# Moving one block's value projection, the flag's norms, the magnitude sums and the weight turns in an adaLN layer

## The chip, the cores and the metric

One core of one Trainium2 chip runs the whole layer in one launch. The metric is the device time of that launch in microseconds, as the median of several runs.

## The reference

The layer takes x (2 x 1024 x 256), a condition c (2 x 256) and the weights, all in float32, and computes:

```
sa, ca, ga, sb, cb, gb = (silu(c) @ wmod), six rows of 256 for each batch
ga, gb = their sign times max(|.|, 0.25)
h = layernorm(x) * (1 + ca) + sa
q, k, v = h @ wq.T, h @ wk.T, h @ wv.T          # 16 heads of 16; 8 heads of keys and values
x = x + ga * (softmax(q k / 4) v) @ wo.T
h = layernorm(x) * (1 + cb) + sb
gate, up = split(bf16(h) @ ternary(w_gate_up).T)  # 2 x 1024 hidden columns, weights in groups of 64
x = x + gb * rms_norm(silu(gate) * up) @ ternary(w_proj).T
```

`ternary` rounds a group of 64 weights to -1, 0 or 1 times the mean of the group's magnitudes.

## The kernel before

The 2048 rows are four blocks of 512 (`BLOCKS`), two for each batch. The kernel has these stages:

- **Projections** (`for i in range(BLOCKS)` on each engine). TensorE turns the normed rows of a block (`turn_x`, into `xt_ps`), ScalarE scales and shifts them into `h_bufs[i % 2]` (`modulate`; the two buffers are `h_t` and `attn_t`), and TensorE projects three groups: two of q and one of k (L837). For each group ScalarE writes a float16 copy and a bf16 square (L691, L694), VectorE writes the rest that the float16 copy left (`split_low`, L1329), and SP stores the parts to a scratch in HBM, from where q and k are loaded again in the layout of the scores. Then TensorE sums the squares of q by head (L851), multiplies the values (L857, eight tile products of two, each a float32 product that the trace shows as two instructions), and in between sums the squares of k (`norms_of_k`, L812). ScalarE copies the values to `v_all` (L698).
- **The flag.** VectorE reads the largest norms (`largest_norms`, L1323), and from the norms of all blocks `make_flag` works out whether the scores are small enough for the plain path. Its row is turned on TensorE (L877) and becomes the number `flag` (L1345). TensorE, VectorE and SP load it and branch; with these inputs they take the plain path. Ahead of the branch TensorE also turns the gated output weights (`wo_turned`, L872), which ScalarE copies to `wo_g` (L704), and runs three products without a use (`REST_FLAG`, L880).
- **Magnitude sums.** `sum_magnitudes(r, groups)` on VectorE adds up the magnitudes of half of the gate or up weights (1024 of 2048 columns of `w_bf[:, r]`, L1350). There are four such halves, all in the last block of the projections. `w_bf[:, r]` is written by GpSimd (`stage_free`).
- **Attention blocks.** Each of the four blocks has 32 units (8 tiles of keys for each of four quads of heads). In unit u TensorE makes two pairs of scores (`scores`, L913), ScalarE takes the exponentials (L715), and TensorE weighs the values of unit u - 2 (`weigh`, L926, `LAG` = 2) into `pv_ps`. In block 0 three banks of PSUM take the scores in turn, later two. When a quad is complete VectorE takes it out of `pv_ps` (`take_quad`, at units 9, 17, 25 and one unit into the next block); the next quad's first weighing waits for its transpose (L1508).
- **Side work of block 0.** Blocks 1 to 3 carry the feed-forward of the block before them. Block 0 carries the preparation instead, at units that are written out by hand (`AT_...`): VectorE quantises the weights (`quantise`, `scales`), TensorE spreads the gate (`spread_gate`, unit 6, L889), turns the largest weight sums (`turn_top`, unit 22, L996), spreads bounds (`spread_bounds`, unit 24) and turns the ternary weights (`turn_weights`, units 21, 23, 25, 27, 29, 31; L1015, L1022). All of these write one bank, `misc_ps`: a use begins when VectorE has emptied the one before it (`misc_start`, `misc_free`), and the uses are numbered (`FIRST_GATE`, `FIRST_TOP`, `FIRST_BOUNDS`, `FIRST_W`). VectorE's copies of the turned weights are L1640 and L1643, its copy of the gate L1626, at unit 12. `make_scales` at unit 26 is some twenty small steps on VectorE.
- **The end.** The feed-forward of the last block runs by itself (`last_block`).

Each engine runs its own program in order; only semaphores tie them together.

Of the kernel before, what the change touches and what calls it, by code (L numbers as in the profile page):

```python
# [37 lines left out]
P = 128  # L38
HEAD_DIM = 16
# [45 lines left out]
def adaln_layer(nc, x, wq, wk, wv, wo, w_gate_up, w_proj, cond, wmod, out):  # L85
# [26 lines left out]
    with ExitStack() as ctx:  # L112
# [104 lines left out]
        h_bufs = [h_t, attn_t]  # L217
# [63 lines left out]
        v_copied = sem("v_copied")  # L281
        split_made = sem("split_made")
# [88 lines left out]
        AT_GATE, AT_GATE_COPY = 6, 12  # L371
        AT_TOP, AT_BOUNDS, AT_MAKE = 22, 24, 26
# [4 lines left out]
        AT_W = (21, 23, 25, 27, 29, 31)  # L377
# [7 lines left out]
        REST_WEIGHTS, REST_FLAG, REST_LN2, REST_H2 = 14, 3, 21, 4  # L385
# [9 lines left out]
        NORM_SQUARED = (NORM_FREE / NORM_SLACK) ** 2  # L395

# [255 lines left out]
        def _(act):  # L652
# [17 lines left out]
            def modulate(i):  # L670

                for c in range(KC):
                    act.wait_ge(x_turned, KC * i + c + 1)
                    if i >= 2 and c == 0:
                        act.wait_ge(projected, 4 * (i - 1))
                    nc.scalar.activation(h_bufs[i % 2][:, c, :], xt_ps[:, c, :], ACT.Identity,
# [5 lines left out]
            for i in range(BLOCKS):  # L682
                e, b = i % 2, i // 2
                for grp in range(3):
# [3 lines left out]
                    act.wait_ge(projected, 4 * i + grp + 1)  # L688
# [6 lines left out]
                act.wait_ge(projected, 4 * i + 4)  # L695
# [66 lines left out]
        def _(pe):  # L762
# [56 lines left out]
            for i in range(BLOCKS):  # L819
                for grp in range(3):  # L820
# [12 lines left out]
                    for c in range(KC):  # L833
# [3 lines left out]
                        ins = mm(dst, lhs, h_bufs[i % 2][:, c, :], start=(c == 0), stop=(c == KC - 1))  # L837
# [15 lines left out]
                if i:  # L853
                    pe.wait_ge(v_copied, i)
                for t in range(QT):
                    for c in range(KC):
                        ins = mm(v_ps[:, t * P:(t + 1) * P], h_bufs[i % 2][:, c, t * P:(t + 1) * P], wv_t[:, c, :],  # L857
                                 start=(c == 0), stop=(c == KC - 1))
# [35 lines left out]
            def scores(i, u, p, wide):  # L894
# [9 lines left out]
                elif 2 * u + p >= 3:  # L904
                    pe.wait_ge(probs_made, 2 * u + p - 2)
# [831 lines left out]
```

## Time and profile before

| | us |
|---|---|
| median of 3 runs | 411.43 (411.39 to 413.3) |
| the profiled execution's own time | 411.15 |
| its span in the trace | 409.3 |
| TensorE products busy | 388.2 (95%) |
| ScalarE busy | 307.6 (75%) |
| VectorE busy | 288.9 (71%) |
| mean granted TensorE clock | 0.983 |

The span is the time from the first to the last instruction of the profiled execution. Busy shares are means over all stages. The granted clock is given as a share of 2.4 GHz; 0.5 is 1.2 GHz. In a timeline, one line is a run of equal instructions (xN), with the start of the first, the busy time of all, and in brackets the idle time of the engine ahead of it and what ended it.

### The profile page before, as it was taken

How to read it: one execution, taken by the hardware profiler on the slowest of the kernel's cores; microseconds unless marked ns; L12 is line 12 of the kernel's file. 1: busy time of each engine (PE TensorE's matmuls, PEld its weight loads, DVE VectorE, ACT ScalarE, POOL GpSimd, SP SyncE). 2: the span in 40 equal slices, each digit the busy share in tenths (PEclk: the TensorE clock that was granted, in tenths of full speed). 3: DMA queues.
4: the chain of work that ended last, by engine and by line, in shares of the span. 5: the costliest groups of instructions: out<-in, count | busy, mean ns of one | idle time of the engine just before them, and what ended most of it. 6: DMA issues, size and time to landing. Idle time of an engine off the chain costs nothing.

```text
span 409.3 us, 7352 instructions
## 1 busy us (share of the span) xinstructions
PE 388.2 (95%) x2752; PEld 170.1 (42%) x2752; DVE 288.9 (71%) x689; ACT 307.6 (75%) x385; POOL 88.2 (22%) x128
## 2 busy tenths in 40 slices
PE   7999979999999999999999999999999999999994
PEld 7665522113232344443323443433324434346463
DVE  4977879995526667668666676676656756768995
ACT  2546489999988978878979788789797887841760
POOL 3044000000000044343100442432004425310330
PEclk9999989999999999999999999999999999999995
DMA  7944963000000202020300000002000000000001
GB/s 245 358 157 148 276 157 121 0 21 21 1 21 0 60 0 60 2 58 2 111 0 21 2 21 2 19 2 71 2 0 2 2 0 2 2 26 2 26 3 54
DMA packets 17799, 21.23 MB, mean 52 GB/s; under 512 B 2016, under 2 KB 15072, under 8 KB 17760
## 3 DMA queue, kind: packets, MB, share of 16 engines
q1 hardware_dynamic: 16480, 18.62, 15.0%
q0 software_dynamic: 480, 1.57, 1.1%
q10 hardware_dynamic: 800, 0.53, 0.4%
q8 instruction: 24, 0.39, 0.4%
q14 instruction: 15, 0.12, 0.1%
HBM read 13.90 MB, written 6.82 MB: 51 GB/s over the span
## 4 chain that ended last, share of the span: by engine, by line
PE 74%; ACT 11%; DVE 8%; issue 4%; DMA 2%; SPq 0%; DVEq 0%; ACTq 0%
PE pv L926 23%; PE scores L913 12%; PE ffn L966 12%; ACT probs L715 10%; PE ffn L980 6%; PE scores L837 4%; PE scores L1119 2%; PE ffn L857 2%; PE pv L837 2%; DMA w_gu_t<-in_L_attn_wv_dram 2%; PE misc L943 1%; PE ffn L943 1%; PE ffn L1131 1%; PE misc L1131 1%; PE pv L1076 1%
## 5 line engine op out<-in xcount | busy, mean ns | idle before, releaser
L715 ACT ACTIVATE probs<-scores 128x1024 f32<-128x1024 f32 x235 | 229.6, 1040 | 34.6 <-PE scores L913 34.1
L926 PE MATMUL pv<-probs,v_all 128*32 128x512 f32 x1024 | 137.5, 609 | 1.1 <-DVE pv_squares L1508 0.5
L913 PE MATMUL scores<-q_wide_op,k_wide_op 48*128 48x512 f16 x470 | 81.9, 386 | 6.3 <-ACT probs L715 4.0
L913 PEld LDWEIGHTS scores<-q_wide_op,k_wide_op 48*128 48x128 f16 x470 | 19.7, 93 | 92.9 <-ACT probs L715 63.6
L1549 DVE SCALAR_TENSOR_TENSOR w_neg<-w_pos,ffn 128x256 f32<-128x256 f32 x48 | 20.2, 421 | 45.8 <-ACT w_pos L719 45.5
L966 PE MATMUL ffn<-w_stage,w_gu_t 128*128 128x256 f16 x384 | 50.2, 274 | 1.4 <-DVE w_stage L1271 0.8
L966 PEld LDWEIGHTS ffn<-w_stage,w_gu_t 128*128 128x128 bf16 x384 | 33.7, 97 | 38.0 <-issue 33.0
L624 POOL TENSOR_TENSOR w_neg<-w_pos 128x256 f32<-128x256 f32 x42 | 27.4, 653 | 85.1 <-DVE w_pos L1552 85.1
L621 POOL TENSOR_TENSOR w_neg<-w_pos 128x256 f32<-128x256 f32 x6 | 4.0, 668 | 160.1 <-DVE w_pos L1552 107.5
L926 PEld LDWEIGHTS pv<-probs,v_all 128*32 128x32 f32 x1024 | 20.3, 108 | 40.1 <-issue 34.4
L1271 DVE TENSOR_TENSOR w_neg<-w_pos,w_neg 128x256 f16<-128x256 f32 x48 | 34.4, 716 | 1.6
L625 POOL TENSOR_TENSOR w_neg<-w_neg 128x256 f32<-128x256 f32 x42 | 33.1, 787 | 3.3
L980 PE MATMUL ffn<-w_pr_t,w_neg 128*128 128x256 bf16 x192 | 29.0, 274 | 0.0
L719 ACT ACTIVATE w_pos<-ffn,tanh_scale 128x256 f32<-128x256 f32 x48 | 22.9, 476 | 7.6 <-PE ffn L966 7.6
L1552 DVE SCALAR_TENSOR_TENSOR w_pos<-w_neg,hid_scale,ffn 128x256 f32<-128x256 f32 x48 | 23.1, 481 | 1.7
L715 ACT ACTIVATE probs<-ffn 128x1024 f32<-128x1024 f32 x21 | 23.3, 1111 | 0.6 <-PE ffn L913 0.6
L980 PEld LDWEIGHTS ffn<-w_pr_t,w_neg 128*128 128x128 f16 x192 | 16.9, 98 | 6.2 <-issue 2.0
L1508 DVE STREAM_TRANSPOSE pv_squares<-pv 128x512 f32<-128x512 f32 x16 | 11.4, 711 | 10.9 <-PE pv L926 10.7
L1119 PE MATMUL scores<-w_stage,w_gu_t 128*128 128x512 f16 x64 | 15.2, 380 | 1.0 <-DVE probs L1687 1.0
L1270 DVE CAST w_neg<-w_pos 128x256 f16<-128x256 f32 x48 | 14.1, 294 | 1.7
L768 PE MATMUL pv<-ident 128*128 128x128 f32 x78 | 11.6, 319 | 1.6 <-POOL ident L564 1.6
L768 PEld LDWEIGHTS pv<-ident 128*128 128x128 f32 x78 | 11.4, 234 | 1.6 <-POOL ident L564 1.6
(227 smaller groups left out, 436.6 us busy)
## 6 DMA issues: line engine op xcount, KB each, us to landing
q_wide_op<-q_scratch SPq DMA_DIRECT2D x32, 96.0 KB, 2.3
k_wide_op<-k_scratch SPq DMA_DIRECT2D x16, 192.0 KB, 3.6
x_sb<-_attn_hidden_states_dram SPq DMA_DIRECT2D x4, 512.0 KB, 8.6
w_stage<-in_L_ffn_w_gate_up_dram SPq DMA_DIRECT2D x2, 1024.0 KB, 14.0
q_scratch<-probs SPq DMA_DIRECT2D x8, 256.0 KB, 2.7
out_dram<-w_stage POOLq DMA_DIRECT2D x6, 256.0 KB, 2.7
w_bf<-in_L_wmod_dram SPq DMA_DIRECT2D x1, 1024.0 KB, 9.2
q_scratch<-probs SPq DMA_DIRECT2D x8, 128.0 KB, 3.2
```

What stands on the lines that cost most here:

```text
L624: steps.then(nc.gpsimd.tensor_tensor(hid_sq, hid[:, s % 2, :], hid[:, s % 2, :], ALU.mult))
L625: nc.gpsimd.tensor_tensor(sq_sum[:, half, :], sq_sum[:, half, :], hid_sq, ALU.add).then_inc(hid_squared, 1)
L715: nc.scalar.activation(probs[:, u % RING, p], scores_bank(i, u, p)[:], ACT.Exp).then_inc(probs_made, 1)
L768: mm(pv_ps[:, 0:P], ident[:], ident[:], start=True, stop=True)
L837: ins = mm(dst, lhs, h_bufs[i % 2][:, c, :], start=(c == 0), stop=(c == KC - 1))
L913: ins = mm(scores_bank(i, u, p)[:, e, :], k_op[rows, 2 * g + p, kt * P:(kt + 1) * P], q_op[rows, i % 2, 2 * g + p, :], start=True, stop=True)
L926: ins = mm(pv_ps[32 * h:32 * h + 32, :], v_all[:, i // 2, g, kt, h // 2, :], probs[:, u % RING, h // 2, h % 2, :], start=(kt == 0), stop=( ...
L966: ins = mm(gu_ps[:, gu, :], w_gu_t[:, c, gu * H + hc * P:gu * H + (hc + 1) * P], h2[:, c, part, half * HALF:(half + 1) * HALF], start=(c = ...
L980: ins = mm(pj_ps[:, t, :], hid_parts[:, s % 2, part, t * P:(t + 1) * P], w_pr_t[:, hc, :], start=(hc == 0 and part == 0 and t == 0), stop= ...
L1119: ins = mm(scores_ps[s % 2][:, gu, :], w_gu_t[:, c, gu * H + s * P:gu * H + (s + 1) * P], h2[:, c, part, :], start=((c, part) == first), s ...
L1271: v.tensor_tensor(parts[1], src, parts[0], ALU.subtract).then_inc(signal, 1)
L1552: v.scalar_tensor_tensor(hid[:, k, :], silu_g, hid_scale[:], gu_ps[:, 1, :], ALU.mult, ALU.mult).then_inc(hid_made, 1)
```

## The change

- The value products of block 2 (`LATE_VALUES`) leave the projections. TensorE makes them in the first attention block, a tile of 128 rows after the scores of each of units 1, 3, 5 and 7 (`value_tile`), into `misc_ps`; VectorE copies them to `v_all` at unit 9 (`copy_values`), where ScalarE copied them before. `products_until(i)` counts the signals of the groups and values that remain.
- In block 2 the norm product of k follows that of q directly; in block 3 it comes ahead of the values.
- In block 3's k ScalarE squares first and copies second (`last_k_high`).
- The flag's row is turned ahead of the output weights, the three products without a use go, and the wait for ScalarE's copies of the output weights moves to unit 1 of attention.
- One of the four magnitude sums moves to block 2, one behind the first split of block 3; two stay at the start of block 3.
- The gate's spread moves from unit 6 to unit 10, the turn of the top from 22 to 23, the bounds from 24 to 25, and the weight turns from units 21, 23, 25, 27, 29, 31 to 22, 24, 26, 28, 30, 31.
- The path for large scores, not taken here, uses `attn_t` in place of `h_t`, since `h_t` is still to be read by the value tiles.

```diff
-        h_bufs = [h_t, attn_t]
+        h_bufs = [h_t, attn_t, h_t, attn_t]
...
-        FIRST_GATE, FIRST_TOP, FIRST_BOUNDS = 0, 2, 4
-        FIRST_W = (1, 3, 5, 6, 7, 8)
-        MISC0 = 3 + W_TURNS
+        FIRST_VALUES, FIRST_GATE, FIRST_TOP, FIRST_BOUNDS = (0,), 1, 3, 5
+        FIRST_W = (2, 4, 6, 7, 8, 9)
+        MISC0 = 4 + W_TURNS
...
-        AT_GATE, AT_GATE_COPY = 6, 12
-        AT_TOP, AT_BOUNDS, AT_MAKE = 22, 24, 26
+        AT_GATE, AT_GATE_COPY = 10, 12
+        AT_TOP, AT_BOUNDS, AT_MAKE = 23, 25, 26
+        LATE_VALUES, AT_VALUES, AT_VALUES_COPY = (2,), ((1, 3, 5, 7),), (9,)
...
-        AT_W = (21, 23, 25, 27, 29, 31)
+        AT_W = (22, 24, 26, 28, 30, 31)
...
+        early = [i for i in range(BLOCKS) if i not in LATE_VALUES]
+        def products_until(i):
+            return 3 * i + sum(n < i for n in early)
...
# ScalarE, projections
-                    nc.scalar.activation(splits[e][:, grp, 0, :], src, ACT.Copy)
+                    last = i == BLOCKS - 1 and grp == 2
+                    if not last:
+                        nc.scalar.activation(splits[e][:, grp, 0, :], src, ACT.Copy)
                     if i and grp == 0:
                         act.wait_ge(norms_summed, 2 * i)
                     nc.scalar.activation(squares[:, grp, :], src, ACT.Square).then_inc(squares_made, 1)
-                act.wait_ge(projected, 4 * i + 4)
+                    if last:
+                        nc.scalar.activation(splits[e][:, grp, 0, :], src, ACT.Copy).then_inc(last_k_high, 1)
+                if i in LATE_VALUES:
+                    continue
+                act.wait_ge(projected, products_until(i) + 4)
...
# TensorE, projections
-                if i:
-                    pe.wait_ge(v_copied, i)
+                if i == BLOCKS - 1:
+                    norms_of_k(i)
+                if i in LATE_VALUES:
+                    norms_of_k(i)
+                    continue
+                if early.index(i):
+                    pe.wait_ge(v_copied, early.index(i))
...
-                    elif t == 1:
+                    elif t == 1 and i < BLOCKS - 1:
                         norms_of_k(i)
...
+            pe.wait_ge(wide_made, 1)
+            turn_in(qn_ps[0:1, 0:HEADS], wide[:], ident[0:HEADS, 0:HEADS]).then_inc(flag_turned, 1)
             pe.wait_ge(h_made, KC * BLOCKS)
             pe.wait_ge(wo_scaled, B * KC * KC)
...
-            pe.wait_ge(wide_made, 1)
-            turn_in(qn_ps[0:1, 0:HEADS], wide[:], ident[0:HEADS, 0:HEADS]).then_inc(flag_turned, 1)
-            pe.wait_ge(v_copied, BLOCKS)
-            for _ in range(REST_FLAG):
-                mm(v_ps[:, 0:P], ident[:], ident[:], start=True, stop=True)
-            pe.wait_ge(wo_copied, B)
+            def value_tile(n, t):
+                if t == 0 and FIRST_VALUES[n]:
+                    misc_start(FIRST_VALUES[n])
+                i = LATE_VALUES[n]
+                for c in range(KC):
+                    ins = mm(misc_ps[:, t * P:(t + 1) * P], h_bufs[i][:, c, t * P:(t + 1) * P], wv_t[:, c, :],
+                             start=(t == 0 and c == 0), stop=(c == KC - 1), skip_group_check=True)
+                if t == QT - 1:
+                    ins.then_inc(misc_made, 1)
...
             def spread_gate():
-                pe.wait_ge(norms_read, 2 * BLOCKS)
+                misc_start(FIRST_GATE)
                 pe.wait_ge(gates_made, 2)
...
                 elif 2 * u + p >= 3:
                     pe.wait_ge(probs_made, 2 * u + p - 2)
+                elif u == 1:
+                    pe.wait_ge(wo_copied, B)
...
# VectorE, projections
                 if i == BLOCKS - 1:
                     dve.wait_ge(stage_free, 2)
-                    for r in range(2):
-                        sum_magnitudes(r, FIRST_GROUPS)
+                    sum_magnitudes(0, LAST_GROUPS)
+                    sum_magnitudes(1, FIRST_GROUPS)
...
                     split_low(i, grp)
-                    if i == BLOCKS - 1 and grp < 2:
-                        sum_magnitudes(grp, LAST_GROUPS)
+                    if i == BLOCKS - 2 and grp == 1:
+                        dve.wait_ge(stage_free, 1)
+                        sum_magnitudes(0, FIRST_GROUPS)
+                    if i == BLOCKS - 1 and grp == 0:
+                        sum_magnitudes(1, LAST_GROUPS)
                     if i == BLOCKS - 1 and grp == 1:
                         make_flag()
...
+            def copy_values(n):
+                dve.wait_ge(misc_made, FIRST_VALUES[n] + 1)
+                i = LATE_VALUES[n]
+                for t in range(QT):
+                    ins = v.tensor_copy(v_all[:, i // 2, :, QT * (i % 2) + t, :, 0:HEAD_DIM],
+                                        misc_ps[:, t * P:(t + 1) * P].rearrange("p (g v c) -> p g v c", g=QUADS, v=2))
+                ins.then_inc(misc_free, 1)
```

## Rows read from the trace of the kernel before

**Rows 1.** The page, part 4: the chain that ended last, shares by engine.

```profile
PE 74%; ACT 11%; DVE 8%; issue 4%; DMA 2%; SPq 0%; DVEq 0%; ACTq 0%
```

**Rows 2.** Timeline of TensorE, end of the projections: start us, busy us, engine line, operation.

```profile
40.86 1.16 PE L857 MATMUL ffn<-wv_t,h_t 128*128 128x128 f32 x8
...
43.26 3.60 PE L837 MATMUL scores<-attn_t,wq_t 128*128 128x512 f32 x8
...
51.43 1.04 PE L872 MATMUL scores<-ident,attn 128*128 128x128 f32 x8
...
54.43 0.39 PE L913 MATMUL scores<-q_wide_op,k_wide_op 48*128 48x512 f16 x2 [1.00 <-issue]
```

**Rows 3.** Timeline of VectorE, the same stretch.

```profile
43.36 2.32 DVE L1350 TENSOR_REDUCE w_sum<-w_bf 128x16 f32<-128x1024 bf16 x2
46.29 0.69 DVE L1329 TENSOR_TENSOR probs<-scores,probs 128x512 f16<-128x512 f32 x1 [0.61 <-ACT probs L694]
...
49.75 0.67 DVE L1323 TENSOR_REDUCE sq_max<-ffn 16x1 f32<-16x512 f32 x1
50.54 0.68 DVE L1323 TENSOR_REDUCE sq_max<-misc 16x1 f32<-16x512 f32 x1
...
52.80 0.14 DVE L1345 TENSOR_SCALAR flag<-flag_f 1x1 int32<-1x1 f32 x1
...
55.09 0.18 DVE L1429 TENSOR_SCALAR w_scale<-w_sum 128x32 bf16<-128x32 f32 x1 [1.55 <-issue]
```

**Rows 4.** Timeline of ScalarE, projections and first attention block.

```profile
40.93 0.59 ACT L694 ACTIVATE probs<-pv 128x512 bf16<-128x512 f32 x1
...
51.63 0.79 ACT L698 ACTIVATE v_all<-ffn 128x128 f32<-128x128 f32 x4 [1.93 <-PE ffn L857]
...
61.80 1.02 ACT L715 ACTIVATE probs<-ffn 128x1024 f32<-128x1024 f32 x1 [0.34 <-PE ffn L913]
...
75.54 1.09 ACT L715 ACTIVATE probs<-ffn 128x1024 f32<-128x1024 f32 x1
```

**Rows 5.** Quarter-microsecond windows: busy time by engine, granted TensorE clock, DMA share, GB/s.

```profile
57.75:58.00 0.25, 0.25 (x8) 0.00 (x0) 0.25 (x1) 0.25 (x2) 0.00 (x0) 0.50 1.01 148
...
61.00:61.25 0.25, 0.25 (x4) 0.00 (x0) 0.25 (x1) 0.25 (x1) 0.00 (x0) 0.69 1.19 287
```

**Rows 6.** Timeline of TensorE, first attention block.

```profile
56.93 0.39 PE L913 MATMUL ffn<-q_wide_op,k_wide_op 48*128 48x512 f16 x2 [0.53 <-ACT probs L715]
...
61.91 1.07 PE L926 MATMUL pv<-probs,v_all 128*32 128x512 f32 x8
...
66.35 1.16 PE L889 MATMUL misc<-ident,gate_spread 128*128 128x128 f32 x8
...
70.83 1.06 PE L926 MATMUL pv<-probs,v_all 128*32 128x512 f32 x8
...
72.98 1.06 PE L926 MATMUL pv<-probs,v_all 128*32 128x512 f32 x8 [0.49 <-ACT probs L715]
...
93.91 0.62 PE L1015 MATMUL misc<-ident_bf,w_bf 128*128 128x128 bf16 x8
...
96.81 0.27 PE L996 MATMUL misc<-ident,w_most 128*2 128x128 f32 x1 [0.64 <-DVE w_gu_t L1640]
```

**Rows 7.** Timeline of VectorE, first attention block.

```profile
72.12 0.72 DVE L1508 STREAM_TRANSPOSE pv_squares<-pv 128x512 f32<-128x512 f32 x1
...
73.16 0.42 DVE L1511 TENSOR_TENSOR attn<-pv_squares,inv_den 128x256 f32<-128x256 f32 x1
...
81.50 0.68 DVE L1626 COPY ffn_gate<-misc 128x512 f32<-128x512 f32 x1
...
86.46 0.72 DVE L1508 STREAM_TRANSPOSE pv_squares<-pv 128x512 f32<-128x512 f32 x1 [0.75 <-PE pv L926]
...
104.64 0.69 DVE L1640 COPY w_gu_t<-misc 128x1024 bf16<-128x1024 bf16 x1
...
108.44 0.69 DVE L1640 COPY w_gu_t<-misc 128x1024 bf16<-128x1024 bf16 x1
```

More of the change, by code:

```diff
@@ L281, in adaln_layer @@
         v_copied = sem("v_copied")
+        last_k_high = sem("last_k_high")
         split_made = sem("split_made")
@@ L384, in adaln_layer @@
         AT_LAST_PJ = 30
-        REST_WEIGHTS, REST_FLAG, REST_LN2, REST_H2 = 14, 3, 21, 4
+        REST_WEIGHTS, REST_LN2, REST_H2 = 14, 21, 4
         MOD_ATTN, MOD_REST = (0, 1), (2, 5, 3, 4)
@@ L674, in modulate @@
                     if i >= 2 and c == 0:
-                        act.wait_ge(projected, 4 * (i - 1))
-                    nc.scalar.activation(h_bufs[i % 2][:, c, :], xt_ps[:, c, :], ACT.Identity,
+                        act.wait_ge(projected, products_until(i - 1))
+                    nc.scalar.activation(h_bufs[i][:, c, :], xt_ps[:, c, :], ACT.Identity,
                                          bias=mod_cols[:, 0, c, i // 2:i // 2 + 1],
@@ L687, in _ @@
                     src = q_ps[:, grp, :] if grp < 2 else k_ps[:]
-                    act.wait_ge(projected, 4 * i + grp + 1)
+                    act.wait_ge(projected, products_until(i) + grp + 1)
                     if i >= 2 and grp == 0:
                         act.wait_ge(split_stored[e], 16 * STORES * (i // 2))
-                    nc.scalar.activation(splits[e][:, grp, 0, :], src, ACT.Copy)
+                    last = i == BLOCKS - 1 and grp == 2
+                    if not last:
+                        nc.scalar.activation(splits[e][:, grp, 0, :], src, ACT.Copy)
                     if i and grp == 0:
@@ L836, in _ @@
                         lhs = wq_t[:, c, grp * P:(grp + 1) * P] if grp < 2 else wk_t[:, c, :]
-                        ins = mm(dst, lhs, h_bufs[i % 2][:, c, :], start=(c == 0), stop=(c == KC - 1))
+                        ins = mm(dst, lhs, h_bufs[i][:, c, :], start=(c == 0), stop=(c == KC - 1))
                         if c == KC - 1:
@@ L852, in _ @@
                 ins.then_inc(norms_summed, 1)
-                if i:
-                    pe.wait_ge(v_copied, i)
+                if i == BLOCKS - 1:
[5 more added lines that the diff above has]
+                    pe.wait_ge(v_copied, early.index(i))
                 for t in range(QT):
                     for c in range(KC):
-                        ins = mm(v_ps[:, t * P:(t + 1) * P], h_bufs[i % 2][:, c, t * P:(t + 1) * P], wv_t[:, c, :],
+                        ins = mm(v_ps[:, t * P:(t + 1) * P], h_bufs[i][:, c, t * P:(t + 1) * P], wv_t[:, c, :],
                                  start=(c == 0), stop=(c == KC - 1))
@@ L920, in weigh @@
                 pe.wait_ge(probs_made, i * (2 * UNITS) + 2 * u + 2)
+                if i == 0 and g == 0 and kt == QT and 1 in LATE_VALUES:
+                    pe.wait_ge(misc_free, FIRST_VALUES[0] + 1)
                 if i == 0 and u == 0:
@@ L1061, in turn @@
                         spread_gate()
+                    elif any(u in at for at in AT_VALUES):
+                        n = [u in at for at in AT_VALUES].index(True)
+                        value_tile(n, AT_VALUES[n].index(u))
                     elif u == AT_TOP:
@@ L1155, in _ @@
             pe.wait_ge(squares_made, 3 * BLOCKS)
-            pe.wait_ge(v_copied, BLOCKS)
+            pe.wait_ge(v_copied, len(early))
             pe.wait_ge(norms_read, 2 * BLOCKS)
@@ L1163, in wide_operands @@
             def wide_operands():
+                pe.wait_ge(wo_copied, B)
                 for i in range(BLOCKS):
@@ L1177, in wide_operands @@
                             lhs = wq_t[:, c, grp * P:(grp + 1) * P] if grp < 2 else wk_t[:, c, :]
-                            ins = mm(dst, lhs, h_t[:, c, :], start=(c == 0), stop=(c == KC - 1))
+                            ins = mm(dst, lhs, attn_t[:, c, :], start=(c == 0), stop=(c == KC - 1))
                         ins.then_inc(gen_projected, 1)
@@ L1328, in split_low @@
                 dve.wait_ge(squares_made, 3 * i + grp + 1)
+                if i == BLOCKS - 1 and grp == 2:
+                    dve.wait_ge(last_k_high, 1)
                 v.tensor_tensor(splits[i % 2][:, grp, 1, :], src, splits[i % 2][:, grp, 0, :],
@@ L1392, in _ @@
                             dve.wait_ge(gen_projected, 3 * i)
-                        v.tensor_scalar(h_t[:, c, :], xt_ps[:, c, :], mod_cols[:, 1, c, i // 2:i // 2 + 1],
+                        v.tensor_scalar(attn_t[:, c, :], xt_ps[:, c, :], mod_cols[:, 1, c, i // 2:i // 2 + 1],
                                         mod_cols[:, 0, c, i // 2:i // 2 + 1], ALU.mult, ALU.add).then_inc(gen_h_made, 1)
@@ L1621, in turn @@
                             scales(r)
-                        if u in units:
-                            quantise(r, units.index(u))
+                        for op, at in enumerate(units):
+                            if u == at:
+                                quantise(r, op)
+                    if u in AT_VALUES_COPY:
+                        copy_values(AT_VALUES_COPY.index(u))
                     if u == AT_GATE_COPY:
```

## The prediction

> **What bounds the kernel now.** I read the profile's page first: on the chain that ended last TensorE holds about three quarters, ScalarE a tenth and VectorE less than a tenth [rows 1]. That is a mean over stages, and the change touches only two of them: the projections (to 54 us) and the first attention block (54 to 115 us). So next came the timelines of TensorE, VectorE and ScalarE over these stretches, then the granted clock in quarter microseconds.
>
> In the projections TensorE runs without a gap up to 53.4 us, but the step that opens attention is the flag, and the flag hangs on VectorE: it sums weight magnitudes, splits, sums, splits, reads the two norms, and only then computes the flag, done at 52.94 [rows 3]. The first scores start 1.49 us later, after a gap put down to nothing but issue [rows 2]. In the first attention block ScalarE's exponentials set the pace where nothing disturbs them: the eighth starts at 61.80 and the 23rd at 75.54, so 13.74 / 15 = 0.916 us each, 1.83 us for the two of a unit [rows 4]. The reader is to see three places where something else is late: at the start, while the clock is low (0.50 from 57.75 to about 61.1) [rows 5], ScalarE sits idle 0.34 us for scores; at 72.98 the first product of the second quad waits 0.49 us (the row names ScalarE, but it also needs VectorE's transpose of quad 0, which ends at 72.84 [rows 7]); at 96.81 the turn of the top waits 0.64 us for VectorE's weight copy [rows 6].
>
> **Start of attention.** The value products of block 2 leave the projections: 16 instructions, eight in 1.1 us (1.16 with the end of the last), so 2.2 us in all [rows 2]. TensorE doesn't gain that much there: the norm product of k now comes straight after that of q, at 40.9, and its squares end only at 40.93 + 0.59 = 41.52 [rows 4]. It waits 0.6 us, and block 3 starts at about 41.9 instead of 43.26 us. But the bound is VectorE. Before: from 43.36 two magnitude sums, then 0.61 us idle for block 3's squares, split, sum, split, sum, norms [rows 3]. After: one of the four sums goes to block 2, where VectorE waits for ScalarE's squares of k anyhow. A sum takes 1.13 us: a split and a sum together 1.73 (46.29 to 49.75 holds two of each), a split 0.60, and half of 2.32 agrees. The two sums still at 43.36 last to 45.6; block 3's first squares are then ready, as its product is 1.4 us earlier, so the idle 0.61 goes; a split and a sum (1.73) and a split (0.60) lead to the norms at 47.96 instead of 49.75. The norm of k is by then summed, ahead of the values, so the 0.19 us idle before the second read goes too. The second norm read starts 0.60 after the first, at 48.56 instead of 50.54: 1.98 us: the flag is made at 50.96.
>
> TensorE finishes block 3's values at about 47.9 and waits there 2.4 us for the flag's row, which now stands ahead of the eight turns of wo. Behind that wait stand those turns (1.0 us) [rows 2], ScalarE's copies of them, and the first scores. The turns fit between the row and the first scores, since 0.55 us of VectorE's flag and 1.49 us of issue lie there anyhow: they end at 51.45, and 1.00 us of issue, as now after the resting products, gives 52.45; 50.96 + 1.49 gives 52.45 as well. The three resting products, which end at 53.43, half a microsecond after the flag, are gone and cost or save nothing there. If the turns were not covered, they would cost 1.0. ScalarE's copies of wo end at 52.1, ahead of the first exponential. Squares before the copy in block 3's k, and the wait of the last split for that copy, cost nothing: VectorE comes to that split after the flag, five microseconds later. The SP queue stores block 3's parts earlier; its loads of quads 2 and 3 follow, with the same distance to their use. **Gain: 1.98 us**, bounds 1.0 (the turns uncovered) and 2.0. VectorE's quantising, which begins 0.66 us after the first scores [rows 2, 3], moves with it.
>
> **Value tiles in units 1, 3, 5, 7.** Each is 0.55 us. Those of units 5 and 7 (1.10) fall between the value weighing of units 2 and 7 (61.91 to 70.83), where the gate's spread now takes 1.1 [rows 6] and leaves: one takes the other's place. The tile of unit 1 falls in the idle 0.53 us before 56.93, free at full clock, 0.55 more if the clock is low. The tile of unit 3 lies where TensorE has no gap, between 56.93 and 61.91, and costs its 0.55. So the weighing of unit 7, that ended at 71.83, ends 0.55 to 1.10 us later against the first scores. VectorE comes to quad 0 at 72.12 [rows 7], 0.25 us after that: this much is covered. **Loss: 0.6 us**, bounds 0 (no low stretch) and 0.85 with the stretch as long as now.
>
> The low clock itself is a case of its own. The row: TensorE idled in three places between 53.43 and 56.93, 1.00 us in the first and 0.53 in the last, and 0.8 us later the clock was at 1.2 GHz and stayed there 3.35 us of full work [rows 2, 5, 6]. The new order idles 2.4 us before the turns and 1.0 after, so I expect one such stretch again, perhaps earlier.
> The Trainium skill ("TensorE: Matmul & The Clock Gate", HAM oscillation) says that gaps between bursts of products bring the array back to half rate, and that this is paid anew after each; the trace agrees with 0.50 after three gaps, and by this rule the missing resting products speak against the change: one stretch, as in the row, leaves the sum below as it is, and two, one for each new gap, would give rival 2's time.
>
> **Copies of values on VectorE, unit 9.** Four copies of 128x128 from PSUM are not in the trace on this engine. Below: 0.60, as one copy of 512 elements (0.68 busy) [rows 7]; above: 1.1, four times ScalarE's 0.28 (its four take 0.79 in a row) [rows 4]. I take 0.75. VectorE idles 0.75 us before quad 1 at 86.46, so they are covered there, but the gate's spread now waits for them.
>
> **Gate spread from unit 6 to unit 10.** At unit 6 it cost ScalarE nothing. At unit 10 it stands behind the product that waits for quad 0. Times of today: that product starts at 72.98, takes 1.0, the scores of unit 10 behind it 0.3 [rows 6]. The spread would then hold TensorE from about 74.35 (VectorE's last step on the quad ends at 73.58 [rows 7], the copies 0.75 later) for 1.1 us; unit 11's first scores land 0.4 on, at 75.85, where ScalarE wants them at 75.54: 0.3 late. One weighing and one pair of scores on (1.3), the second land at 77.2, wanted at 75.54 + 0.92 = 76.46. **Loss: 0.8 us**; bounds 0 (if the copies and the quad are early) and 1.4.
>
> **Weight turns one unit later.** VectorE's copy of the first quarter no longer stands in the way of the turn of the top: 0.64 saved at most [rows 6]. A unit with a turn (0.55, 0.62 with the end of its last product [rows 6]) is TensorE's: 1.57 + 0.55 against ScalarE's 1.83. One without is ScalarE's: 1.83 against (70.83 - 61.91 - 1.1) / 5 = 1.57. The turns start a unit later, so 0.26 is lost again. **Gain 0.4**, bounds 0 and 0.64. The last two turns now stand in units 30 and 31; between them lies a unit of products (1.57), which covers the copy (0.69). The scales made at unit 26 now come ahead of a weight copy instead of behind it. They fill the 3.80 us from one copy to the next, less the copy's 0.6 [rows 7]: 3.2 and the copy lie between the bounds of unit 25 and the turn in unit 28, three units (4.7 us) and a turn later. Without that cover they would cost up to 3.2.
>
> **Sum:** -1.98 + 0.6 + 0.8 - 0.4 = **-1.0 us**. Against the profiled execution's own 411.15 us (span 409.3 and 1.85 around it) 410.15; the median shown is 0.28 above it, so for a median I say **410.4 us**.
>
> **Rivals.**
> 1. *The cover holds*: the clock recovers before the weighing starts, or the lead of three score banks swallows tile and spread. For it: TensorE's first two units have no weighing, thus over 1 us of room. Against: 0.49 and 0.34 us of waits already now. Then -1.98 - 0.4 to -0.64: -2.4 to -2.6, 409.0 to 408.8. Chance 0.22.
> 2. *A longer low clock* (the other side): the missing resting products and the 2.4 us wait put the clock low and it stays low for two stretches. A further 3.35 us at half rate, in a part where TensorE has no gap, costs 1.7: +0.7, 412.1; a third +2.4. It decides from 2.0 us more of low clock on than before, since half of that eats the gain. For it: the new idle is longer than the one that brought the clock down; against: from the first weighing on TensorE would be busy without a gap, and in the row this ended the stretch. Chance 0.15, half of it beyond +2.06.
> 3. *The start moves less than the flag*: the turns behind the wait, or block 3's squares, hold the first scores at 53.4. Then -1.0 + 0.6 + 0.8 - 0.4 = 0: 411.4. For it: two paths end within 0.1 us of each other; against: both are taken from rows. Chance 0.13.
>
> **Chances.** The forecast has 0.50, with its own range -1.7 to -0.2 (409.7 to 411.2). The range over cases: 408.9 (rival 1 nearly whole) to 412.2 (one further low stretch). 0.5% is 2.06 us, about what a measurement of this kernel tells from no change. Faster by more than that: rival 1, mostly; slower: the longer half of rival 2. Faster 0.21, same 0.71, slower 0.08.
>
> **What would show it.** The first scores near 52.45 and the flag's VectorE step near 50.9 (else rival 3). TensorE's wait of some 2.4 us for the flag's row. Granted clock: one stretch of about 3.4 us at 0.50, not two. The weighing of unit 7 ending 18.0 to 18.5 us after the first scores (17.4 now). ScalarE idle 0.3 and 0.4 us around unit 11, after the spread. No wait of the turn of the top for a weight copy. What would make it wrong: a start that moves by 3 us, a spread that nobody waits for, or a loss in the later blocks, which I hold unchanged.

## The result and the profile after

| | before | after |
|---|---|---|
| median of 22 runs, us | 411.54 (410.29 to 414.61) | 410.62 (408.91 to 411.47) |
| ratio of the runs | | 0.9964, 95% interval 0.9951 to 0.9977 |
| profiled execution, us (span) | 411.15 (409.3) | 410.63 (408.9) |

The median fell by 0.92 us where 1.0 was forecast; the ratio, which goes by means, is 1.5 us (0.9 to 2.0). A later group of runs, with the kernel before in it again, gave 0.9963 (0.9948 to 0.9977).

The two spans can't be set against each other as they stand. Windows of half a microsecond (start and end, length; busy time by engine; granted clock, DMA share, GB/s) of the kernel after, far ahead of anything that was changed:

```profile
12.00:12.50 0.50, 0.22 (x3) 0.00 (x0) 0.50 (x3) 0.50 (x1) 0.00 (x0) 1.00 1.08 369
12.50:13.00 0.50, 0.19 (x1) 0.22 (x2) 0.47 (x4) 0.50 (x2) 0.00 (x0) 0.50 1.08 344
...
15.50:16.00 0.50, 0.50 (x2) 0.34 (x1) 0.50 (x2) 0.00 (x0) 0.00 (x0) 0.59 1.10 352
```

In this execution the clock went to 1.2 GHz for 3.4 us at 12.5, within a wait of TensorE of 0.59 us in the first projections (12.22 to 12.81). The profiled execution of before has the same wait of 0.59 us, but the clock did not fall there. By block 1's norms everything is 1.72 us late. At the end it is the other way round: the last stretch of low clock begins at 401.6 us after and at 399.1 before. So I count from a point that both share: VectorE's first read of block 1's norms (35.66 before, 37.38 after), and end at the first products of wo in block 1 (120.62 and 121.63). In between lie 84.96 us before and 84.25 after: 0.71 less.

TensorE and VectorE at the end of the projections (timelines: start, busy, engine line, operation, and idle time ahead with what ended it), which answer to [rows 2] and [rows 3]:

```profile
43.30 0.38 PE L826 MATMUL misc<-probs,k_heads 128*16 128x512 bf16 x1 [0.65 <-ACT probs L704]
43.61 3.70 PE L851 MATMUL scores<-attn_t,wq_t 128*128 128x512 f32 x8
...
50.02 2.05 PE L876 MATMUL ffn<-wv_t,attn_t 128*128 128x128 f32 x16
52.07 0.17 PE L887 MATMUL ffn<-ident,wide 16*1 16x16 f32 x1
52.18 1.09 PE L893 MATMUL scores<-ident,attn 128*128 128x128 f32 x8
54.26 0.39 PE L940 MATMUL scores<-q_wide_op,k_wide_op 48*128 48x512 f16 x2 [0.99 <-DVE probs L1364]
```

```profile
45.08 2.32 DVE L1385 TENSOR_REDUCE w_sum<-w_bf 128x16 f32<-128x1024 bf16 x2
47.33 0.67 DVE L1364 TENSOR_TENSOR probs<-scores,probs 128x512 f16<-128x512 f32 x1
...
50.25 0.67 DVE L1356 TENSOR_REDUCE sq_max<-misc 16x1 f32<-16x512 f32 x1
...
51.88 0.14 DVE L1377 TENSOR_REDUCE wide<-sq_prod 16x1 f32<-16x2 f32 x1
...
52.48 0.14 DVE L1380 TENSOR_SCALAR flag<-flag_f 1x1 int32<-1x1 f32 x1
```

Less the 1.72 us, the flag is done at 50.90 (50.96 forecast) and the first scores start at 52.54 (52.45 forecast). VectorE has no idle time left from its sums to `wide`, which the flag's row is made of. But look at the row of the flag (L887): there is no idle time ahead of it. TensorE ends the values at 52.07, and VectorE's `wide` is ready at 52.02. They arrive together. So they did in the kernel before, where the row stood behind the turns of wo (VectorE, then TensorE):

```profile
52.18 0.14 DVE L1342 TENSOR_REDUCE wide<-sq_prod 16x1 f32<-16x2 f32 x1
...
52.39 0.17 PE L877 MATMUL ffn<-ident,wide 16*1 16x16 f32 x1
```

`wide` was ready at 52.32, and TensorE came from the turns to the row without idle time.

The first attention block, TensorE and then VectorE, which answer to [rows 6] and [rows 7]:

```profile
56.17 0.71 PE L903 MATMUL misc<-wv_t,h_t 128*128 128x128 f32 x4
...
57.33 1.93 PE L955 MATMUL pv<-probs,v_all 128*32 128x512 f32 x8
...
71.64 1.07 PE L955 MATMUL pv<-probs,v_all 128*32 128x512 f32 x8
...
73.71 1.06 PE L955 MATMUL pv<-probs,v_all 128*32 128x512 f32 x8 [0.47 <-DVE pv_squares L1555]
74.70 0.39 PE L940 MATMUL scores<-q_wide_op,k_wide_op 48*128 48x512 f16 x2
75.28 1.16 PE L914 MATMUL misc<-ident,gate_spread 128*128 128x128 f32 x8 [0.19 <-DVE v_all L1498]
...
99.53 0.27 PE L1025 MATMUL misc<-ident,w_most 128*2 128x128 f32 x1
```

```profile
72.84 0.72 DVE L1555 STREAM_TRANSPOSE pv_squares<-pv 128x512 f32<-128x512 f32 x1 [1.05 <-PE pv L955]
...
74.34 0.88 DVE L1498 COPY v_all<-misc 128x128 f32<-128x128 f32 x4
...
88.06 0.72 DVE L1555 STREAM_TRANSPOSE pv_squares<-pv 128x512 f32<-128x512 f32 x1 [0.82 <-PE pv L955]
```

ScalarE behind the gate's spread, with [rows 4]:

```profile
76.86 1.02 ACT L729 ACTIVATE probs<-ffn 128x1024 f32<-128x1024 f32 x1 [0.64 <-PE ffn L940]
78.12 1.94 ACT L729 ACTIVATE probs<-scores 128x1024 f32<-128x1024 f32 x2 [0.23 <-PE scores L940]
```

The reader sees the tile of unit 1 (L903), which ends as the clock falls, the first weighing in the low clock (1.93 for eight instructions; 1.06 later), VectorE idle 1.05 us ahead of quad 0 where it came without a wait before, the spread held 0.19 us by the copies of values and ScalarE idle behind it, and the turn of the top (L1025) without the 0.64 us wait. The clock, to be read with [rows 5], was low for 3.4 us once, from 56.9 to 60.3:

```profile
56.75:57.00 0.25, 0.25 (x4) 0.10 (x2) 0.25 (x1) 0.25 (x1) 0.00 (x0) 0.74 1.01 357
...
60.25:60.50 0.25, 0.25 (x4) 0.10 (x8) 0.25 (x1) 0.25 (x1) 0.00 (x0) 0.93 0.70 180
```

### The profile page after: what moved, and what is told of

It is laid out like the page before. It is cut to its first block, busy times and chain, and to the rows that moved or that the text cites. A ratio compares the mean times of both kernels' runs of the same rounds, so it can differ in the third digit from the quotient of the medians.

```text
span 408.9 us, 7342 instructions
## 1 busy us (share of the span) xinstructions
PE 387.7 (95%) x2746; PEld 168.8 (41%) x2746; DVE 289.7 (71%) x693; ACT 307.1 (75%) x381; POOL 88.2 (22%) x128
## 4 chain that ended last, share of the span: by engine, by line
PE 76%; ACT 10%; DVE 7%; issue 3%; DMA 2%; SPq 0%; DVEq 0%; ACTq 0%
PE pv L955 25%; PE scores L940 13%; PE ffn L995 12%; ACT probs L729 9%; PE ffn L1009 6%; PE scores L851 4%; PE scores L1151 2%; PE pv L851 2%; PE ffn L876 2%; DMA w_gu_t<-in_L_attn_wv_dram 2%; PE misc L972 1%; PE ffn L972 1%; PE ffn L940 1%; PE scores L819 1%; DVE pv_squares L1555 1%
## 5 line engine op out<-in xcount | busy, mean ns | idle before, releaser
L940 PEld LDWEIGHTS scores<-q_wide_op,k_wide_op 48*128 48x128 f16 x470 | 19.6, 93 | 92.8 <-ACT probs L729 62.6
L701 ACT ACTIVATE probs<-scores 128x512 f16<-128x512 f32 x8 | 4.8, 597 | 11.2 <-PE scores L851 11.2
```

The lines of the kernel that those rows point to most:

```text
L940: ins = mm(scores_bank(i, u, p)[:, e, :], k_op[rows, 2 * g + p, kt * P:(kt + 1) * P], q_op[rows, i % 2, 2 * g + p, :], start=True, stop=True)
```

## The experiments

Each kernel is read in the same four pieces: from the norm read to the first scores, from there to VectorE's take of quad 0, to that of quad 1, and to the first products of wo in block 1. The pieces repeat within 0.01 us where the clock is the same (the changed kernel was profiled twice). All times in us; "low" is the low clock within the first 9 us of attention; each ratio is against the kernel before in the same group of runs. Its median was 411.54 in the group of the first two rows, 412.22 for the four rows from "sums as before" on, 411.47 for "the same again" and "the same, gaps filled", and 411.58 for the other four, so medians of different groups can't be set against each other.

| kernel | to scores | to quad 0 | to quad 1 | to wo | sum | low | median | ratio, 95% |
|---|---|---|---|---|---|---|---|---|
| before | 18.77 | 17.69 | 14.34 | 34.16 | 84.96 | 3.4 | 411.54 | 1 |
| changed | 16.88 | 18.58 | 15.22 | 33.57 | 84.25 | 3.4 | 410.62 | 0.9951 to 0.9977 |
| sums as before | 17.52 | 18.06 | 15.21 | 33.57 | 84.36 | 0 | 410.24 | 0.9929 to 0.9965 |
| values stay, spread at 6 | 18.15 | 17.57 | 14.42 | 33.57 | 83.71 | 3.4 | 409.47 | 0.9912 to 0.9959 |
| spread at 13 | 16.88 | 18.59 | 14.55 | 33.20 | 83.22 | 3.4 | 409.50 | 0.9904 to 0.9947 |
| spread at 6, tiles 11 to 15 | 16.88 | 17.57 | 15.72 | 33.10 | 83.27 | 3.4 | 409.98 | 0.9931 to 0.9975 |
| flag's row last | 17.54 | 18.58 | 15.22 | 33.57 | 84.91 | 3.4 | 411.85 | 0.9952 to 1.0012 |
| turns early | 16.88 | 18.58 | 15.21 | 34.16 | 84.83 | 3.4 | 411.59 | 0.9964 to 1.0011 |
| tiles 5, 7, 11, 13, spread at 18 | 16.88 | 19.11 | 14.28 | 33.87 | 84.14 | 6.8 | 409.28 | 0.9902 to 0.9953 |
| the same again | 16.88 | 17.79 | 14.29 | 33.86 | 82.82 | 3.4 | 409.07 | 0.9905 to 0.9951 |
| the same, gaps filled | 16.89 | 17.57 | 14.28 | 33.86 | 82.60 | 0 | 408.09 | 0.9884 to 0.9947 |
| spread at 6, tiles 11 to 15, gaps filled | 16.88 | 17.57 | 15.73 | 33.10 | 83.28 | 0 | 409.36 | 0.9927 to 0.9974 |

The medians scatter with the clock (the runs of the changed kernel lie in groups near 409.0, 409.8 and 410.7, with mean clocks mostly of 0.993, 0.989 and 0.983), so the pieces decide below.

**The sums as before.**

```diff
-                    sum_magnitudes(0, LAST_GROUPS)
-                    sum_magnitudes(1, FIRST_GROUPS)
+                    for r in range(2):
+                        sum_magnitudes(r, FIRST_GROUPS)
...
-                    if i == BLOCKS - 2 and grp == 1:
-                        dve.wait_ge(stage_free, 1)
-                        sum_magnitudes(0, FIRST_GROUPS)
-                    if i == BLOCKS - 1 and grp == 0:
-                        sum_magnitudes(1, LAST_GROUPS)
+                    if i == BLOCKS - 1 and grp < 2:
+                        sum_magnitudes(grp, LAST_GROUPS)
```

> The changed kernel with the four magnitude sums back where they were (two at the start of block 3, one behind each of its first two splits). Theory (the start of attention hangs on VectorE): the norms and the flag come one sum, 1.13 us, later; TensorE waits about 1 us for the flag's row; first scores 1.1 us later against the split of block 2's k; total 1.1 us above the changed kernel, about 0.3 below the kernel before. Rival (TensorE's products bound the start, and taking block 2's values out of them is what moves it): first scores where the changed kernel has them, total as the changed kernel.

TensorE's timeline:

```profile
54.08 0.17 PE L887 MATMUL ffn<-ident,wide 16*1 16x16 f32 x1 [1.12 <-DVE wide L1377]
54.18 1.09 PE L893 MATMUL scores<-ident,attn 128*128 128x128 f32 x8
55.77 0.39 PE L940 MATMUL scores<-q_wide_op,k_wide_op 48*128 48x512 f16 x2 [0.50 <-issue]
...
71.88 1.07 PE L955 MATMUL pv<-probs,v_all 128*32 128x512 f32 x8
```

The flag comes 1.13 us later, as expected, and TensorE waits 1.12. But the first scores come only 0.64 later, neither the theory's 1.1 nor the rival's 0: from the last product to the first scores there is 0.50 us where the other thirteen profiles have 0.99 to 1.04. From the flag it is 1.15 us here, 1.64 in the changed kernel and 1.49 before, so 0.3 to 0.5 us of that time in those two is not the flag's; what it is was not tried. The rest of the forecast fails too: the sum is 0.11 above the changed kernel, not 1.1, because quad 0 comes 0.52 earlier, in an execution without low clock in attention. There the weighing of unit 7 (last row) ends 17.18 us after the first scores, with the four tiles in their places, against 18.45 in the changed kernel, and VectorE takes quad 0 without a wait. At full clock the tiles do not hold it: 17.18 lies ahead of the 17.57 at which VectorE takes the quad, at the earliest, in the other runs.

**Values stay in the projections; the spread back at unit 6.**

```diff
-        LATE_VALUES, AT_VALUES, AT_VALUES_COPY = (2,), ((1, 3, 5, 7),), (9,)
+        LATE_VALUES, AT_VALUES, AT_VALUES_COPY = (), (), ()
-        AT_GATE, AT_GATE_COPY = 10, 12
+        AT_GATE, AT_GATE_COPY = 6, 12
...
```

The uses of `misc_ps` are numbered as before, and the spread, its first use again, waits for the norms to be read as before.

> The changed kernel with block 2's values left in the projections and the gate's spread back at unit 6; all else as changed. Theory: block 3 starts 1.35 us later than in the changed kernel, its values end later, the flag's row is turned behind them: first scores about 1.0 us later than in the changed kernel, but no value tiles and no spread behind quad 0 in the attention block (0.6 + 0.8 us saved): total 0 to 0.4 us below the changed kernel, about 1.4 below the kernel before. Rival (tiles and spread are free, the start is all): total 1.0 us or more above the changed kernel.

VectorE:

```profile
43.40 2.32 DVE L1388 TENSOR_REDUCE w_sum<-w_bf 128x16 f32<-128x1024 bf16 x2
46.34 0.69 DVE L1367 TENSOR_TENSOR probs<-scores,probs 128x512 f16<-128x512 f32 x1 [0.61 <-ACT probs L704]
...
49.18 0.68 DVE L1359 TENSOR_REDUCE sq_max<-ffn 16x1 f32<-16x512 f32 x1 [0.43 <-PE ffn L865]
```

The first scores come 1.27 us later than in the changed kernel (1.0 expected): VectorE waits 0.61 us for ScalarE's squares of block 3's first product, which TensorE makes later, and then 0.43 us for TensorE's norms. Against that quad 0 comes 1.01 and quad 1 0.80 us earlier, and the sum is 0.54 us below the changed kernel. With the units that they were given, the moves of the values and of the spread together cost 0.54 us more than they bring; this run doesn't separate the two. (With the spread at 13, below, the moved values are 0.49 us better than this kernel.)

**The spread at unit 13.**

```diff
-        AT_GATE, AT_GATE_COPY = 10, 12
+        AT_GATE, AT_GATE_COPY = 13, 15
```

> The changed kernel with the gate's spread at unit 13 in place of 10 (copy at 15). Theory (at unit 10 the spread stands behind the product that waits for quad 0): ScalarE's idle 0.64 and 0.23 us behind the spread go, 0.2 to 0.4 may come back at unit 13; total 0.5 us below the changed kernel. Rival (the spread only takes time that ScalarE loses to quad 0 anyhow): total as the changed kernel.

From quad 0 to quad 1 14.55 us in place of 15.22, and from there 0.37 less again: VectorE comes to quad 1 without a wait here, so part of what TensorE gained shows only behind it. That is 1.03 less in all, twice the forecast. ScalarE's waits behind the spread are gone:

```profile
79.92 1.16 PE L914 MATMUL misc<-ident,gate_spread 128*128 128x128 f32 x8
```

ScalarE has no wait in the trace from here to 105 us.

**The spread at 6, the tiles at 11, 13, 14 and 15.**

```diff
-        FIRST_VALUES, FIRST_GATE, FIRST_TOP, FIRST_BOUNDS = (0,), 1, 3, 5
+        FIRST_VALUES, FIRST_GATE, FIRST_TOP, FIRST_BOUNDS = (1,), 0, 3, 5
-        AT_GATE, AT_GATE_COPY = 10, 12
+        AT_GATE, AT_GATE_COPY = 6, 9
-        LATE_VALUES, AT_VALUES, AT_VALUES_COPY = (2,), ((1, 3, 5, 7),), (9,)
+        LATE_VALUES, AT_VALUES, AT_VALUES_COPY = (2,), ((11, 13, 14, 15),), (16,)
...
```

> The changed kernel with the gate's spread at unit 6 (copy at 9) and the value tiles at units 11, 13, 14 and 15, copied at 16. Theory: no tile falls in the low clock and no spread behind quad 0; five units give 1.3 us of room for 2.2 us of tiles, so some 0.3 us of ScalarE's time is lost there; total 1.0 us below the changed kernel, about 2.1 below the kernel before. Rival (the loss is the low clock alone, wherever the tiles stand): the first quad ends no earlier after the first scores than in the changed kernel, total as the changed kernel.

TensorE and VectorE:

```profile
54.28 0.39 PE L943 MATMUL scores<-q_wide_op,k_wide_op 48*128 48x512 f16 x2 [0.99 <-issue]
...
70.64 1.06 PE L958 MATMUL pv<-probs,v_all 128*32 128x512 f32 x8
...
71.85 0.72 DVE L1558 STREAM_TRANSPOSE pv_squares<-pv 128x512 f32<-128x512 f32 x1
```

0.98 less than the changed kernel, as expected, but by other amounts: quad 0 comes at 17.57, VectorE's own time (it takes the quad without a wait), 1.01 earlier, in spite of the same stretch of low clock, so the rival falls; the tiles then cost 1.4 between the quads against the kernel before (15.72 and 14.34), not 0.3; and the last piece gives 0.47 back.

**The flag's row behind the turns of wo, with the resting products.**

```diff
-            pe.wait_ge(wide_made, 1)
-            turn_in(qn_ps[0:1, 0:HEADS], wide[:], ident[0:HEADS, 0:HEADS]).then_inc(flag_turned, 1)
             pe.wait_ge(h_made, KC * BLOCKS)
...
+            pe.wait_ge(wide_made, 1)
+            turn_in(qn_ps[0:1, 0:HEADS], wide[:], ident[0:HEADS, 0:HEADS]).then_inc(flag_turned, 1)
+            pe.wait_ge(v_copied, len(early))
+            for _ in range(3):
+                mm(v_ps[:, 0:P], ident[:], ident[:], start=True, stop=True)
+            pe.wait_ge(wo_copied, B)
```

> The changed kernel with the flag's row turned behind the turns of wo again, the wait for ScalarE's copies of the values and three resting products behind it, as before. Theory: in the changed kernel the flag's row and the end of block 3's values meet within 0.1 us, so the turns of wo ahead of the row put the flag 0.9 us later; first scores 17.7 to 17.8 us after VectorE's norm read of block 1 (16.88 in the changed kernel, 18.77 before), total 0.85 above the changed kernel. Rival (the row's place makes nothing out, the flag waits for VectorE anyhow): first scores at 16.9, total unchanged.

TensorE:

```profile
50.15 2.05 PE L876 MATMUL ffn<-wv_t,attn_t 128*128 128x128 f32 x16
52.03 1.04 PE L891 MATMUL scores<-ident,attn 128*128 128x128 f32 x8
53.00 0.17 PE L896 MATMUL ffn<-ident,wide 16*1 16x16 f32 x1
```

First scores 0.66 us later (17.54), 0.2 less than expected; the flag comes 0.81 later, and the rival falls. The row's place, the resting products and the waits with them are worth two thirds of a microsecond together; this run doesn't separate them.

**The turns at their units of before.**

```diff
-        AT_TOP, AT_BOUNDS, AT_MAKE = 23, 25, 26
+        AT_TOP, AT_BOUNDS, AT_MAKE = 22, 24, 26
-        AT_W = (22, 24, 26, 28, 30, 31)
+        AT_W = (21, 23, 25, 27, 29, 31)
```

> The changed kernel with turn of the top, bounds and weight turns back at their units of before (22, 24; 21, 23, 25, 27, 29, 31). Theory: the turn of the top waits about 0.6 us for VectorE's weight copy again; from the take of quad 1 to the first products of wo 34.2 us (33.57 in the changed kernel, 34.16 before); total 0.5 above the changed kernel. Rival (the place of the turns makes nothing out; the rest of the block absorbs the wait): 33.6 us, total unchanged.

The wait is back, and the last piece is that of before to 0.01 us:

```profile
98.58 0.27 PE L1025 MATMUL misc<-ident,w_most 128*2 128x128 f32 x1 [0.63 <-DVE w_gu_t L1690]
```

So the move of the turns is worth 0.59 us, nearly the whole wait.

**Tiles at 5, 7, 11 and 13, the spread at 18.**

```diff
-        AT_GATE, AT_GATE_COPY = 10, 12
+        AT_GATE, AT_GATE_COPY = 18, 20
-        LATE_VALUES, AT_VALUES, AT_VALUES_COPY = (2,), ((1, 3, 5, 7),), (9,)
+        LATE_VALUES, AT_VALUES, AT_VALUES_COPY = (2,), ((5, 7, 11, 13),), (14,)
```

> The changed kernel with the value tiles at units 5, 7, 11 and 13 (copied at 14) and the gate's spread at 18 (copied at 20). Theory (each unit of the first block has 0.26 us of room on TensorE, and what stands in the first four units or behind quad 0 is paid): quad 0 taken 17.6 us after the first scores (18.58 in the changed kernel), quad 1 14.4 us behind it (15.22), from there to the first products of wo 33.6; in all 1.5 us less than the changed kernel from VectorE's norm read of block 1 to the first products of wo (84.25). Rival (ScalarE's time is lost wherever the 3.3 us of products stand): 84.0 or more.

Between the quads 14.28, as expected; but quad 0 came at 19.11. Its clock was low from 55.8 to 62.6, in two stretches on end:

```profile
55.50:56.00 0.50, 0.29 (x2) 0.00 (x0) 0.47 (x2) 0.50 (x1) 0.00 (x0) 0.81 0.77 68
...
58.50:59.00 0.50, 0.50 (x6) 0.13 (x4) 0.47 (x2) 0.50 (x1) 0.00 (x0) 0.50 0.59 158
...
62.50:63.00 0.50, 0.50 (x6) 0.18 (x8) 0.50 (x1) 0.50 (x1) 0.00 (x0) 0.86 0.99 401
```

It was profiled again, along with the changed kernel.

> The kernel with the value tiles at units 5, 7, 11 and 13 and the gate's spread at 18, profiled again. In its first profile two stretches of low clock lay behind each other after the first scores (6.8 us) and quad 0 was taken at 19.11 us. Theory: with one stretch of 3.4 us quad 0 is taken 17.6 us after the first scores, and the way from VectorE's norm read of block 1 to the first products of wo is 82.7 us (84.25 in the changed kernel). Rival (the missing tiles of units 1 and 3 leave TensorE so idle that the second stretch belongs to this kernel): 6.8 us of low clock and 84.1 again.

> The changed kernel once more, on the same chip as the next three, for their comparison. Theory: from VectorE's norm read of block 1 to the first scores 16.88 us again, and from the take of quad 0 to that of quad 1 15.2; only the stretches of low clock, and with them the total, may differ by up to 1.7 us each.

TensorE and VectorE, with one stretch:

```profile
70.93 1.07 PE L955 MATMUL pv<-probs,v_all 128*32 128x512 f32 x8
...
72.13 0.72 DVE L1555 STREAM_TRANSPOSE pv_squares<-pv 128x512 f32<-128x512 f32 x1 [0.25 <-PE pv L955]
```

Quad 0 comes at 17.79 and the sum is 82.82, 1.43 below the changed kernel (1.5 expected); the second stretch had cost 1.32. The kernel runs without it too, so the rival falls. The changed kernel repeated every piece (16.88, 18.59, 15.21, 33.57; median 410.57 and ratio 0.9963 in the group where this one had 409.07 and 0.9928).

**Gaps filled.**

```diff
                 for u in range(UNITS):
+                    if i == 0 and u == 2:
+                        mm(misc_ps[:, 0:P], ident[:], ident[:], start=True, stop=True)
                     scores(i, u, 0, wide)
+                    if i == 0 and u == 1:
+                        for _ in range(2):
+                            mm(misc_ps[:, 0:P], ident[:], ident[:], start=True, stop=True)
```

This edit was put on the two kernels with later tiles.

> The kernel with the gate's spread at unit 6 and the value tiles at 11, 13, 14, 15, with three products without a use in the two gaps of TensorE between the first scores (two behind the first scores of unit 1, one ahead of those of unit 2). If these gaps are what brings the clock to 1.2 GHz there, no stretch of low clock stands in the first 8 us after the first scores, and the weighing of unit 7 ends some 0.6 us earlier than the 16.36 + 1.06 us after them; VectorE comes to quad 0 only at 17.6, so the total gains 0.1 at most. If the wait of 1 us ahead of the first scores is enough, the stretch stays, 3.4 us long, and nothing moves.

> The kernel with filled gaps, spread at 6 and tiles at 11, 13, 14, 15, profiled again. In its first profile the attention block had no low clock, but the projections had 6.8 us of it. If the fills keep the clock up, the attention block is free of it again, whatever the projections do; if that was the chip's own phase, a stretch may stand there.

> The same with three products without a use in TensorE's two gaps between the first scores. If the gaps bring the low clock, no stretch of it stands in the first 8 us after the first scores, quad 0 at 17.6 and 82.7 us from the norm read to the first products of wo. If not, a stretch of 3.4 us or more stays.

In all three profiles the first attention block was free of low clock. The nine microseconds from the first scores on, with the tiles at 5, 7, 11 and 13:

```profile
55.33:64.33 9.00, 8.39 (x60) 2.43 (x60) 8.22 (x9) 8.49 (x10) 0.00 (x0) 1.00 1.00 254
```

Quad 0 came at 17.57, VectorE's own time: the weighing of unit 7 ended 0.55 us before (17.02; 0.40 earlier than with one stretch, where 0.6 was expected). So the higher clock brought no more than 0.2 us against one stretch (82.60 and 82.82). But all three had 6.8 us of low clock in the projections, from 10.6 to 10.9 us on, and so had the kernel with the sums as before, which has no fills and no low clock in attention either. So the fills are not shown to be the cause; that stays open. The second profile of the version with the tiles at 11 to 15, a single run, repeated its pieces within 0.01 us. The version with the tiles at 5, 7, 11 and 13 and the fills had the lowest median: 408.09 (six runs from 407.31 to 411.10), ratio 0.9915 (0.9884 to 0.9947), in the group where the changed kernel had 410.57. Its interval overlaps that of the version without fills.

## Why the prediction was right, and where not

**Start of attention, -1.98: measured -1.89.** VectorE's chain ran as worked out, step by step, and the flag came within 0.06 us of the forecast. What failed is the step "TensorE finishes block 3's values at about 47.9 and waits there 2.4 us", and with it "the bound is VectorE" as the whole story. The prediction gives no working for the 47.9, and its own rows say otherwise: before, block 3 took 8.17 us from its first product to the first turn of wo (43.26 to 51.43 [rows 2]), and from its start at 41.9, which came as forecast, that leads to 50.1. Measured, less the 1.72 us, are 50.35, 2.4 us later than I said and within 0.05 us of VectorE's `wide`. In the run with the flag's row last TensorE goes on 1.88 us after its first value product (50.15 to 52.03); here that would be 51.90, so VectorE was the later of the two by 0.1 us. The size came out right by luck: VectorE's time was right, and TensorE's was just no later. So the moves work together: without the sums' move 0.64 us of the start are lost, without the values' move 1.27, without the row's place and what moved with it 0.66. The product of k's norm behind q's, and its wait (0.65, forecast 0.6), came as said.

**Value tiles, +0.6: measured +0.89**, just beyond the bound of 0.85. The mechanism is the one named, and it needs the low clock: at full clock, in the run with the sums as before, the same tiles do not hold quad 0. The weighing of unit 7 ended 18.45 us after the first scores, 0.99 later than before (17.46), which is within the forecast of 0.55 to 1.10; but its parts were others. Without the tiles of units 1 and 3 it ends at 17.66 (the spread at 18, one stretch of low clock), without any tile and with the spread at 6 at 17.42. So the tiles of 1 and 3 cost 0.8 us, and those of 5 and 7 0.2 more than the spread whose place they take, where I had put nothing. Neither tile ran in the low clock: that of unit 1 filled the idle time ahead of it (by the second scores of unit 3, at 61.19 in both profiles, it had cost 0.02 us against the kernel with later tiles), so the 0.8 is nearly all the tile of unit 3, against 0.55. The bound was passed because I credited VectorE with 0.25 us of cover. It takes the quad 0.13 us after the weighing's end (72.71 and 72.84), which I had left out, so the cover was 0.10, and 0.99 less 0.10 is the 0.89.

**Copies of values, 0.75: measured 0.80** (0.88 busy for four, the next step 0.80 us after the first). They were covered ahead of quad 1, where VectorE was idle 0.82.

**Gate spread, +0.8: measured +0.88**, with ScalarE idle 0.64 and 0.23 us where 0.3 and 0.4 were expected. Unit 13 takes 0.67 of this back at the quad and 0.37 behind it; the 0.21 that are left at the quad were not taken apart.

**Weight turns, -0.4: measured -0.59.** ScalarE's room that I took off (0.26) hardly counted. The kernel with the old units gives exactly the old length.

**Sum, -1.0: measured -0.71** over the stretch that the change touches, and 0.92 in the medians. By the ratio it is 1.5. What lies between is not settled: outside this stretch the two kernels are the same, but where low clock falls differs by execution. In the two profiles it can be followed: the span after is 1.72 us longer ahead of the stretch, 0.71 shorter in it and 1.44 shorter behind it. The last stretch of low clock, which lasts to the end of both traces, is 3.0 us shorter after (7.3 against 10.3), and half of that, an estimate for half the clock, is 1.5.

**The low clock: one stretch of 3.4 us, as expected**, though the 2.4 us of idle time that I built on did not exist; TensorE was idle 0.99 us ahead of the first scores and 0.77 after them. The page of the Trainium skill cited in the prediction ("TensorE: Matmul & The Clock Gate", HAM oscillation) says that gaps between bursts of products bring the half rate back. The traces agree in part: a stretch of 3.4 us stands behind such gaps before and after, but none in the run with the sums as before, where TensorE idled 1.12, 0.50 and 0.77 us. The missing resting products, by that rule a loss, cost nothing that shows: with and without them one stretch of the same length stands there.

**The rivals.** *The cover holds* did not come true here; it held for the tiles at full clock, and the later placements show what it was worth in all: 1.0 to 1.65 us. *A longer low clock* is real but belongs to the execution: in the first profile with the spread at 18 a second stretch cost 1.32 us at quad 0, against my 1.7. *The start moves less than the flag* fell: the flag moved 2.04 us and the first scores 1.89.

## What to carry to other kernels

A step that two engines reach together moves by its full amount only if both are made earlier, so work out the arrival of each, and check the length of each stage against its rows of before, before anything rests on it. Work moved into a stage whose pace another engine sets is free only where the pace-setter has a lead: here it was paid behind a product that waits for another engine, and right behind a stretch of low clock that had used up the lead. When totals scatter by more than the effect, cut the trace at points that all kernels share and compare the pieces.

## What the runs showed of the hardware

The time from the last product ahead of the branch to the first behind it is not constant: 0.99 to 1.04 us in the thirteen profiles where TensorE shows no wait ahead of the flag's row, 0.50 us in the one where it had waited 1.12 us for it; why was not tried. Stretches of low clock of 3.4 and 6.8 us were seen in the first 65 us, at places that differ between executions of one kernel. The second of two on end made quad 0 1.32 us later, and one ahead of the change's stage made all that follows 1.72 us later. A wait of 0.59 us of TensorE at the same place had a fall of the clock in it in one execution and none in another, so idle time alone does not tell where the clock falls.
